# First transfers asked for at once and in halves, the first norm on two engines, the last attention output in two parts

### What is the reference?

```python
x = x + attn(layernorm(x))
x = x + ffn(layernorm(x))
# attn: 8 heads; x of a sequence is reshaped, so head h is rows 256h..256h+255
q = (x @ Mq).reshape(B, 8, 2048, 64); k = (x @ Mk).reshape(B, 8, 2048, 64)
v = (x @ Mv).reshape(B, 8, 2048, 128)
w = softmax(einsum('bhik,bhjk->bhij', q, k) / 8, axis=2)
out = einsum('bhij,bhjv->bhiv', w, v).reshape(B, 2048, 1024)
# ffn
base = x @ W.T
proj = l2norm(x @ Wp.T + bp)
lw = softmax(proj @ l2norm(sim) * exp(min(temp, clamp)))
y = base + (top-1 entry of lw) * (x @ Wd_e.T) @ Wu_e.T
```

### What was edited?

- The weights wk and wq are loaded in halves of their columns (each half 8 pieces of 256 columns in every partition row), without a wait for the first tokens; block 0's tokens come in two halves as well. The other tokens wait for the second half of wk.
- Block 0's norm is applied by VectorE (5 of 8 groups) and ScalarE (3 of 8, as scale and bias).
- Block 1's statistics come after the copies of block 0's keys; its means come after the first pair of scores; the pieces of slot 0 start after pair 2 instead of pair 1.
- The router's preparation and the statistics of block 2 stand earlier in VectorE's list.
- At the end: the first half of block 15's attention output goes ahead of block 14's projection, the second is cut in 12 and 4 tiles around the gates, ffn follows. In the last ffn the low-rank part of six tiles goes ahead of the seventh and eighth tile.

```diff
-FIRST = {-2: ("N",), -1: ("K0", "K1", "N", "Q0", "Q1"),
+FIRST = {-2: ("N",), -1: ("K0", "K1", "Q0", "Q1", "N"),
...
                 if b >= 2:
-                    e.wait_ge(d_h1, 8 if b == 2 else 8 * b)
+                    e.wait_ge(d_h1, 5 if b == 2 else 8 * b - 3)
+                    if b == 2:
+                        e.wait_ge(a_h1, 3)
                 c0 = (b % 8) * 2048
-                e.dma_start(xg1[:] if b == 1 else xg[:],
-                            dr[f"xn{b // 8}"].ap()[:, c0:c0 + 2048]
-                            ).then_inc(x_in[b % 2], 16)
+                if b == 0:
+                    for i in range(2):
+                        c = slice(i * 1024, (i + 1) * 1024)
+                        e.dma_start(xg[:, c], dr["xn0"].ap()[:, c]).then_inc(x_0[i], 16)
+                else:
...
             load_tokens(0)
             e.dma_start(quart[:], dr["quart"].ap()).then_inc(W["quart"], 16)
-            wait_parity(e, x_in, 0, 16)
+
+            e.wait_ge(W["wk1"], 16)
             load_tokens(1)
             load_tokens(2)
...
         def gpsimd_prog(e):
-
-            wait_parity(e, x_in, 0, 16)
-            e.dma_start(identp[:], dr["identc"].ap()).then_inc(W["identc"], 16)
-            e.dma_start(wk[:], dr["wk"].ap()).then_inc(W["wk"], 16)
-            e.dma_start(wq[:], dr["wq"].ap()).then_inc(W["wq"], 16)
+            for name, w in (("wk", wk), ("wq", wq)):
+                for u in range(2):
+                    c = slice(u * 256, (u + 1) * 256)
+                    e.dma_start(w.rearrange("p (d c) -> p d c", c=512)[:, :, c],
+                                dr[name].ap().rearrange("p (d c) -> p d c", c=512)[:, :, c]
+                                ).then_inc(W[f"{name}{u}"], 16)
+                if name == "wk":
+                    e.dma_start(identp[:], dr["identc"].ap()).then_inc(W["identc"], 16)
             e.dma_start(wv[:], dr["wv"].ap()).then_inc(W["wv"], 16)
...
             keys(-1, 0)
             keys(-1, 1)
-            first_means(-1)
             queries(-1, 0)
...
             for pair in range(16):
                 scores(0, pair)
+                if pair == 0:
+                    first_means(-1)
...
-                if pair >= 1:
-                    first_blocks(7 * pair - 7, 7 if pair < 14 else 5 if pair == 14 else 0)
-                if pair == 8:
+                if pair >= 2:
+                    first_blocks(7 * pair - 14, 7 if pair < 15 else 5)
+                if pair == 9:
                     first_means(0)
...
             t = NBLK
+            output(t, 0, 16)
             project(t, 0)
             project(t, 1)
-            output(t, 0, 16)
+            output(t, 16, 12)
             gates(t)
+            output(t, 28, 4)
             ffn(t, 0)
-            output(t, 16, 16)
             ffn(t, 1)
             ffn(t, 2)
             statistics(t + 1)
...
             gates(t + 1)
             last_main(5)
+            read_out(e, t + 1, "G")
+            for ot in range(6):
+                last_up(ot)
             read_out(e, t + 1, "P1")
-            last_main(6)
-            read_out(e, t + 1, "G")
-            for ot in range(7):
+            for ot in range(6, 8):
+                last_main(ot)
                 last_up(ot)
-            last_main(7)
-            last_up(7)
...
+            def apply_0():
+
+                e.wait_ge(a_r1, 1)
+                e.wait_ge(d_fv, 2)
+                e.scalar_tensor_tensor(nmr, mv[:, :, 0], -1.0, rs1[:], op0=ALU.mult,
+                                       op1=ALU.mult).then_inc(d_nm, 1)
+                for i in range(5):
+                    e.tensor_scalar(h1g[:, :, i * 32:(i + 1) * 32],
+                                    xg[:, i * 256:(i + 1) * 256].rearrange(
+                                        "p (k j) -> p k j", j=32),
+                                    mv[:, i, 0:1], rs1[:, i:i + 1],
+                                    op0=ALU.subtract, op1=ALU.mult).then_inc(d_h1, 1)
+                e.wait_ge(a_h1, 3)
...
             first_stats(0)
             first_variance(-2)
-            first_apply(0, 0)
-            first_apply(0, 1)
+            apply_0()
             transpose_h1(0, 0)
             transpose_h1(0, 1)
-            first_stats(1)
             keys(-1, 0)
             keys(-1, 1)
+            first_stats(1)
             first_variance(-1)
...
+            prep_start()
             keys(0, 0)
             keys(0, 1)
+            first_stats(2)
             queries(0, 0)
             queries(0, 1)
-            first_stats(2)
-            prep_start()
...
             scale_values(t, 3)
+            add_attention(t, 0)
             logits(t, 0)
             logits(t, 1)
             winner(t)
             gate_down(t)
             gates(t)
-            add_attention(t, 0)
+            add_attention(t, 1)
             add_ffn(t, 0)
-            add_attention(t, 1)
+            sum_last()
             add_ffn(t, 1)
-            sum_last()
             add_ffn(t, 2)
...
             first_norm(0)
-            first_norm(1)
+            e.wait_ge(d_nm, 1)
+            for i in range(5, 8):
+                e.activation(h1g[:, :, i * 32:(i + 1) * 32],
+                             xg[:, i * 256:(i + 1) * 256].rearrange("p (k j) -> p k j", j=32),
+                             AF.Identity, bias=nmr[:, i:i + 1], scale=rs1[:, i:i + 1]
+                             ).then_inc(a_h1, 1)
...
-            exps(0, 0, 15)
+            exps(0, 0, 2)
+            first_norm(1)
+            exps(0, 2, 13)
             prep()
```

More of the change, by code:

```diff
@@ L213, in build_program @@
         lsim = pc[:, 90:105]
-        tmpt = S("tmpt", [128, 2], F32)
+        tmpt = pc[:, 105:107]
+        nmr = pc[:, 107:115]
         bcol = pb[:, 0:256]
@@ L224, in build_program @@
         W = {n: sem("w_" + n) for n in
-             ["wq", "wk", "wv", "wwt", "wpd", "wup", "identc", "wpn", "simx",
+             ["wq0", "wq1", "wk0", "wk1", "wv", "wwt", "wpd", "wup", "identc", "wpn", "simx",
               "brow", "bcol", "tempw", "cst", "quart"]}
+        x_0 = [sem(f"x_0{i}") for i in range(2)]
         x_in = [sem(f"x_in{i}") for i in range(2)]
@@ L262, in build_program @@
         d_fv = sem("d_fv")
+        d_nm = sem("d_nm")
         d_h1 = sem("d_h1")
@@ L281, in build_program @@
         a_ge = sem("a_ge")
+        a_h1 = sem("a_h1")
         a_ks = sem("a_ks")
@@ L340, in load_tokens @@
                 if b >= 2:
-                    e.wait_ge(d_h1, 8 if b == 2 else 8 * b)
+                    e.wait_ge(d_h1, 5 if b == 2 else 8 * b - 3)
+                    if b == 2:
+                        e.wait_ge(a_h1, 3)
                 c0 = (b % 8) * 2048
-                e.dma_start(xg1[:] if b == 1 else xg[:],
-                            dr[f"xn{b // 8}"].ap()[:, c0:c0 + 2048]
-                            ).then_inc(x_in[b % 2], 16)
+                if b == 0:
[3 more added lines that the diff above has]
+                else:
+                    e.dma_start(xg1[:] if b == 1 else xg[:],
+                                dr[f"xn{b // 8}"].ap()[:, c0:c0 + 2048]
+                                ).then_inc(x_in[b % 2], 16)
             def load_residual(b):
@@ L352, in load_residual @@
                 if b == 0:
-                    e.wait_ge(d_h1, 16)
+                    e.wait_ge(d_h1, 13)
                 if b == 1:
@@ L595, in keys @@
                     wait_transposed(e, b)
-                    if b == 0:
-                        e.wait_ge(W["wk"], 16)
+                if b == 0:
+                    e.wait_ge(W[f"wk{u}"], 16)
                 if first == 0:
@@ L613, in queries @@
                     return
-                if b == 0 and u == 0 and first == 0:
-                    e.wait_ge(W["wq"], 16)
+                if b == 0:
+                    e.wait_ge(W[f"wq{u}"], 16)
                 if first == 0:
@@ L997, in first_stats @@
                     return
-                wait_parity(e, x_in, b, 16)
+                if b % 2:
+                    wait_parity(e, x_in, b, 16)
+                elif b:
+                    e.wait_ge(x_in[0], 16 * (b // 2))
                 for i in range(8):
+                    if b == 0 and i % 4 == 0:
+                        e.wait_ge(x_0[i // 4], 16)
                     e.bn_stats(bnst[:, 6 * i:6 * i + 6],
@@ L1043, in transpose_h1 @@
                 if half == 0:
-                    e.wait_ge(d_h1, 8 * (b + 1))
+                    e.wait_ge(d_h1, 8 * b + 5)
                     if b >= 2:
@@ L1435, in first_norm @@
                 if b:
-                    e.wait_ge(d_h1, 8 * b)
+                    e.wait_ge(d_h1, 8 * b - 3)
                 e.wait_ge(d_fv, 2 * (b + 1))
```

### What did one profiled run look like?

How to read it: one execution, slowest core, us unless ns; L and a number is a source line. 1 busy time by engine, 2 the same in 40 slices (tenths; PEclk the granted TensorE clock), 3 DMA queues, 4 the chain that set the end, 5 groups by cost and what they waited for, 6 DMA issues and landing times.

```text
span 867.7 us, 17128 instructions; the slowest of 8 cores (860.6 to 867.7 us)
## 1 busy us (share of the span) xinstructions
PE 810.3 (93%) x5130; PEld 428.3 (49%) x5130; DVE 501.6 (58%) x1124; ACT 607.2 (70%) x1283; POOL 201.1 (23%) x167
## 2 busy tenths in 40 slices
PE   0688988999999999999999999999999999999786
PEld 0444433464555546464555546464545546454455
DVE  5344455566566666556566667656566656443535
ACT  0287874777777777878777777778777777778601
POOL 1000031232305022232304023231404123232330
PEclk9899997999999999999999999999999999999898
DMA  7946320130211313030211313030121303011202
GB/s 162 193 93 147 73 97 12 31 115 15 99 62 49 110 49 111 7 129 24 93 67 50 110 50 110 1 137 23 68 92 50 110 1 111 1 55 45 98 1 97
DMA packets 12743, 63.96 MB, mean 74 GB/s; under 512 B 1904, under 2 KB 3440, under 8 KB 6000
## 3 DMA queue, kind: packets, MB, share of 16 engines
q1 hardware_dynamic: 10752, 55.69, 18.3%
q0 software_dynamic: 1904, 7.17, 5.2%
HBM read 49.33 MB, written 16.78 MB: 76 GB/s over the span
## 4 chain that ended last, share of the span: by engine, by line
PE 89%; DMA 3%; issue 3%; DVE 2%; ACT 1%; POOL 0%; DVEq 0%; ACTq 0%; POOLq 0%
PE ps_x L511 15%; PE ps_o L551 14%; PE ps_o L553 13%; PE ps_m L528 12%; PE ps_m L652 12%; PE ps_m L622 7%; PE ps_m L604 6%; PE ps_m L586 4%; DMA s_wq<-wq 3%; PE ps_m L568 2%; PE ps_m L657 1%; ACT s_E L1364 1%; DMA s_xg<-xn 1%; PE ps_x L711 1%; PE ps_m L671 0%
## 5 line engine op out<-in xcount | busy, mean ns | idle before, releaser
L1364 ACT ACTIVATE s_E<-ps_x 128x1024 bf16<-128x1024 f32 x512 | 520.4, 1021 | 174.6 <-PE ps_x L513 174.3
L551 PE MATMUL ps_o<-s_E,s_vs 128*128 128x512 bf16 x512 | 196.3, 383 | 0.1
L553 PE MATMUL ps_o<-s_E,s_vs 128*128 128x512 bf16 x512 | 195.0, 381 | 0.0
L528 PE MATMUL ps_m<-s_wv,s_h1T 128*128 128x512 bf16 x512 | 122.4, 380 | 1.6 <-DVE s_vr L904 1.6
L652 PE MATMUL ps_m<-s_h,s_wwt 128*128 128x256 bf16 x960 | 121.6, 273 | 0.0
L437 POOL TENSOR_TENSOR s_xsq<-s_x 128x1024 f32<-128x1024 f32 x15 | 28.4, 1892 | 387.9 <-DVE s_x L1083 387.9
L652 PEld LDWEIGHTS ps_m<-s_h,s_wwt 128*128 128x128 bf16 x960 | 90.4, 98 | 26.1 <-issue 13.3
L1364 ACT ACTIVATION_READ_ACCUMULATOR s_E<-ps_x 128x1 f32 x512 | 102.2, 200 | 0.0
L511 PE MATMUL ps_x<-s_qn,s_kn 64*128 64x512 bf16 x256 | 99.1, 387 | 3.1 <-ACT s_E L1364 2.1
L511 PE MATMUL ps_x<-s_qn,s_ks 64*128 64x512 bf16 x256 | 96.4, 376 | 4.8 <-ACT s_E L1364 4.4
L513 PE MATMUL ps_x<-s_qn,s_ks 64*128 64x512 bf16 x256 | 99.2, 387 | 0.0
(11 more groups left out here) (134 smaller groups left out, 988.3 us busy)
## 6 DMA issues: line engine op xcount, KB each, us to landing
s_x<-xt SPq DMA_DIRECT2D x16, 1024.0 KB, 5.4
s_xg<-xn SPq DMA_DIRECT2D x15, 1024.0 KB, 4.8
y<-s_x SPq DMA_DIRECT2D x15, 1024.0 KB, 4.0
s_ks<-s_kn SPq DMA_DIRECT2D x30, 128.0 KB, 3.1
s_wv<-wv POOLq DMA_DIRECT2D x1, 2048.0 KB, 35.0
s_wwt<-wwt POOLq DMA_DIRECT2D x1, 2048.0 KB, 19.9
s_x<-xn SPq DMA_DIRECT2D x1, 1024.0 KB, 6.8
s_wk<-wk POOLq DMA_DIRECT2D x1, 1024.0 KB, 14.3
```

The costliest lines, as they stand in the source:

```text
L528: mm = e.matmul(out[:], h1T[b % 2][:, d, tt * 128:(tt + 1) * 128], wv[:, d * 1024 + s * 512:d * 1024 + (s + 1) * 512], start=(d == 0), sto ...
L551: e.matmul(ps_o[:, 0:512], w, et[:, 0:512], start=(i % 16 == 0), stop=(i % 16 == 15))
L553: e.matmul(ps_o[:, 512:1024], w, et[:, 512:1024], start=(i % 16 == 0), stop=(i % 16 == 15)).then_inc(p_o, 1)
L1364: e.activation(etile(g), ps_x[g % 2][:], AF.Exp, bias=0.0, scale=SCALE, accum_out=spart[b % 2][:, i:i + 1]).then_inc(a_e, 1)
```

### How long did it take before?

| what | value |
|---|---|
| time, median of 3 (lowest to highest) | 869.29 us (868.43 to 869.55) |
| the profiled execution: time / span of its slowest core | 869.22 us / 867.7 us |
| busy: TensorE / ScalarE / VectorE / GpSimd | 93% / 70% / 58% / 23% |
| chain of waits of the whole span | TensorE 89%, transfers 3%, issue 3%, VectorE 2% |
| TensorE busy in 40 to 60 / 60 to 80 us | 16.55 / 18.28 of 20 us |
| first tokens (1 MB): issue / first norm statistics begin | 1.07 / 7.41 us |
| wk, wq, wv: issue | 8.63, 9.16, 9.68 us |
| wk, wq, wv: issue to landing | 14.3, 22.9, 35.0 us |
| block 0 normed and transposed | 18.88 us |
| TensorE busy in 815 to 829 / 829 to 841 / 841 to 853 / 853 to 868 us | 11.61 / 11.98 / 6.49 / 10.93 us |

### Faster or slower?

The kernel now needs 0.77% more time.

| | before | after |
|---|---|---|
| median of all executions, timed side by side | 868.74 us | 875.72 us |
| median of those with an undisturbed clock | 868.74 us | 875.28 us |
| ratio after / before (95% interval) | | 1.0077 (1.0066 to 1.0088) |
| the profiled execution: time / span of the slowest core | 869.22 / 867.7 us | 875.71 / 874.2 us |
| statistics of the last block but one (in slot 15) to the end of the span | 867.7 - 810.9 = 56.8 us | 874.2 - 818.5 = 55.7 us |

In some executions the cores of one die, or of both, had a lower granted clock and the time was 3 to 17% longer; every time and ratio from here on leaves these out.

A forecast was written before the change was run, and what follows sets the result against it. TensorE was taken to bound the kernel (93% busy), waiting for transfers at the start. Start 2 to 3 us lost, end 1 us won: 869.3 + 2.5 - 1 = 870.8 us, range 862.5 to 874.5.

The forecast's parts named there:

- the term of the transfers: Start: weights no longer wait for the first tokens; queries and copy then put scores near 38, 2 us earlier.
- scores near 38: Start: everything queued up to the second query half lands near 34 to 36, so scores start 2 us earlier than 40.00.
- the means of block 1 behind the first scores: Start: block 1's keys wait about 8.7 us after the scores' start, not 3.1; TensorE loses about 4.5 us.
- a slow clock after that gap: Start: after TensorE's gap before block 1's keys, a slow clock may cost 1 to 2 us.
- The sum: Whole kernel: 869.3 before, plus 2.5 for the start, minus 1 for the end, gives 870.8 us.
- The second half of the query weights gains nothing: Start: doubted gain; queues alternate by row, 8 KB token and wpn rows overtake 512 B pieces; landing near 34 to 36.
- The end wins 1 us: End: last block's statistics about 0.3 to 0.7 us earlier, last additions freed about 0.6 earlier, together 1 us won.
- The other side: Start: queues share by bytes, query weights near 26, scores near 31, time about 864.5 us; chance of faster overall 0.38.

### Why the prediction had the direction and not the loss

The main cause of the slowdown is the new order and shape of the first transfers. The weights come in rows of 512 B, and block 1's tokens are asked for only at 18.05 us, behind the second half of wk. So two things that slot 0 needs land late: the second half of wq at 38.5 us, where all of wq had landed at 32.1, and block 1's tokens at 41.4, where they had landed at 14.2. Block 1's keys start at 53.15 us instead of 43.08. With the transfers put back as before, and all else changed, the kernel took 868.65 us, beside 869.3 before and 875.3 changed. With the weights whole and block 1's tokens asked for at once, both together, it took 864.4 and 865.4 us; with whole weights alone 872.1, with early tokens alone 875.3.

**The step that failed** is the term of the transfers. The prediction let them win 2 us, with scores near 38 instead of 40.00, and took its loss from elsewhere: the means of block 1 behind the first scores (4.5 us) and a slow clock after that gap (1 to 2). The runs showed the opposite. The transfers cost some 6.6 us (875.3 us with them, 868.65 without). Putting the means of block 1 ahead of the first scores again, with the transfers of before, brought only 1.2 us (868.65 to 867.4; 2.6 us on the median core). The forecast of a slower kernel thus came true mainly for another reason than the one given, and that is in good part luck.

The transfers' term went wrong in two places, which stand close behind one another:

- *Scores near 38; they started at 43.00.* The landing of the second half of wq was to come near 34 to 36 and came at 38.5: wk, in pieces, was to land near 14 and landed at 18.0. The queries then took longer: after 10.91 us of idle TensorE, 16 matmuls took 3.49 us, where 16 had taken 1.91 at 25.45. At 8.7 us behind the scores, block 1's keys would have started near 46.7 by the prediction's figures, and near 51.7 with the measured scores.
- *Block 1's tokens: no term at all.* The sum took them as landed. They landed at 41.4, and the chain from there (statistics, means, norm, transposition) took 11.7 us more, to 53.15. The same 11.7 us stand between landing and keys with whole weights (38.74 to 50.47) and with the tokens held back for wq (45.25 to 56.97). On the profiled core the tokens are the later of the two by 1.5 us only, which is why early tokens alone won nothing: the keys then stood 8.9 us behind scores at 44.52, at 53.41.

The rest, point by point:

- *The second half of the query weights gains nothing, because rows of the two queues alternate and the long token rows overtake the short pieces.* Right by mechanism. With the tokens held back until wq had landed, its second half came at 29.1 us instead of 38.5. The prediction drew too small a cost from it.
- *The means behind the first scores make block 1's keys wait 8.7 us instead of 3.1.* The gap was right (8.7 us measured with the transfers of before, 3.1 with the order of before too); its price was not, as said above. The slow clock was there and is part of that price: with the transfers of before, the first 14 matmuls of block 1's keys took 3.14 us in the new order and 1.70 in the old. In the changed kernel the granted clock in 40 to 60 us was 0.61 instead of 1.00.
- *The end wins 1 us.* Right: from the statistics in slot 15 to the end 55.7 us instead of 56.8, with 0.5 us won by the last block's statistics and the rest by the last additions.
- *The other side: the queues share by bytes, the query weights land near 26, the time is about 864.5 us.* This did not happen in the changed kernel. Its price lacked the same term: with whole weights wq landed at 24.3 us and the time was still 872.1, since the tokens came late. With early tokens as well, wq landed at 27.0 and the time was 864.4 and 865.4; the scores, at 34.18, were later than the 31 that it named.

### What carries over to other kernels?

Asking for transfers earlier added no bandwidth here once the transfer engines were full (1.02 busy and 137 GB/s in the first 20 us, 0.73 and 160 before); it changed who lands last, so list what each stage needs, in order of need, and price the second stage's loads as well as the first's, and the small tables too (whole weights asked for at once put off one of 64 KB from 9.6 to 17.3 us). Do not cut a load into pieces whose rows get short while long rows wait in another queue. When two late landings feed one point, mending either alone may show little (3 to 4 us and nothing here, some 10 together), so try them together before dropping either.

### What did the runs show of the hardware?

The trace's records of single rows, counted by queue and size in the first 60 us of before and after (own count, median time of one row on one transfer engine):

```
rows                                   count    ns each   bytes per ns
tokens and wpn, 8 KB                    512      322        25.4   (before)
wk, wq, 8 KB (cast from 16 KB)          256      734        11.2   (before)
wk, wq and identity, 512 B (cast)      4224       60         8.5   (after)
wv, 16 KB (cast from 32 KB)             128     1402        11.7   (after)
```

The 512 B pieces move 8.5 bytes per ns where whole rows move 11.2 (13.1, at 625 ns each, in the run with whole weights asked for at once). Counted at the source, where they are twice as long, whole rows move 22.3 to 26.2, about as many as the tokens' 25.4 without a cast. By the two rows of the table, an estimate: that alone would add some 1.8 us to a 1 MB weight (128 rows of 60 ns on each of 16 engines make 7.7 us, 8 rows of 734 ns make 5.9). Most of the delay of wq's second half is the alternation: 9.3 of the 14 us between its landing at 38.5 and that of the whole wq at 24.3 came back when the token rows were held.

Two queues with work took turns about row by row here, whatever the rows' length. Before, from 31 to 41 us, 103 rows of 120 B of a table in the tokens' queue passed beside 101 rows of 16 KB of wv. So a small load suffers beside long rows: this table's 15 KB took 27.9 us before, partly behind 1 MB of tokens in its own queue and then until wv had landed.

A cast load from GpSimd's queue started late: wk was asked for at 1.58 us and its first row moved at 7.25 (1.55 and 6.61 with whole weights), so "at once" gave the weights some 5 us less than it seems to.
